# A bias product in an expert layer, contracted over 128 zero-padded partitions instead of 38

### Which function is being tuned?

```python
rh = relu(features @ router_w1 + router_b1)
expert_logits = softmax(rh @ router_w2 + router_b2)
top_w, top_i = top_k(expert_logits, 2)
routing_weights = softmax(top_w)
h1 = relu(einsum('bsd,edh->bseh', features, expert_w1) + expert_b1)
h2 = relu(einsum('bseh,ehf->bsef', h1, expert_w2) + expert_b2)
expert_out = einsum('bsef,efo->bseo', h2, expert_w3) + expert_b3
sel = take_along_axis(expert_out, top_i[:, :, :, None], axis=2)
combined = sum(sel * routing_weights[..., None], axis=2)
```

### Which lines change?

The two operands of the bias product are laid out over 128 partitions instead of 38. `b3_chosen` is cleared by a memset of its own, VectorE writes its first 38 partitions as before, and the product reads all 128. The waits for the constants count one memset more.

```diff
-        b3_hl = sb("b3_hl", [HD + NX, D], F32R)
-        b3_chosen = sb("b3_chosen", [HD + NX, NS], F32R)
+        b3_hl = sb("b3_hl", [128, D], F32R)
+        b3_chosen = sb("b3_chosen", [128, NS], F32R)
...
             nc.gpsimd.memset(b3_hl[:, :].bitcast(F32), 0.0).then_inc(s_const, 1)
+            nc.gpsimd.memset(b3_chosen[:, :].bitcast(F32), 0.0).then_inc(s_const, 1)
...
-            pool.wait_ge(s_const, 3)
+            pool.wait_ge(s_const, 4)
...
                 if u == 2:
-                    nc.tensor.matmul(out_bank, b3_chosen[:, j:j + 1].broadcast_to([HD + NX, SLOT]), b3_hl[:, :],
+                    nc.tensor.matmul(out_bank, b3_chosen[:, j:j + 1].broadcast_to([128, SLOT]), b3_hl[:, :],
                                      start=True, stop=False)
...
-            act.wait_ge(s_const, 3)
+            act.wait_ge(s_const, 4)
...
-            nc.vector.tensor_scalar(b3_chosen[:, :], expert_of, own_expert[:, 0:1], None, ALU.is_equal).then_inc(s_experts, 1)
+            nc.vector.tensor_scalar(b3_chosen[0:few, :], expert_of, own_expert[:, 0:1], None, ALU.is_equal).then_inc(s_experts, 1)
```

### What did one profiled run look like?

How to read it: one execution, slowest core, us unless ns; L and a number is a source line. 1 busy time by engine, 2 the same in 40 slices (tenths; PEclk the granted TensorE clock), 3 DMA queues, 4 the chain that set the end, 5 groups by cost and what they waited for, 6 DMA issues and landing times.

```text
span 926.8 us, 16182 instructions
## 1 busy us (share of the span) xinstructions
PE 797.8 (86%) x4706; PEld 671.0 (72%) x4706; DVE 486.0 (52%) x1640; ACT 226.9 (24%) x662; POOL 590.6 (64%) x604
## 2 busy tenths in 40 slices
PE   0669888887999999899799798999196999999996
PEld 0347565676699798689689777776195888888885
DVE  4845443445246555445456354996763555555552
ACT  1312211210322122122122211444001333333332
POOL 4177777777777777777777761701304677777764
PEclk9999999977899999799799799998556999999998
DMA  7774445333333333333333332353202444545543
GB/s 189 174 196 126 128 130 158 102 104 107 103 108 104 102 108 102 103 105 103 105 103 104 104 101 97 108 156 109 81 1 57 65 76 78 78 73 81 79 63 43
DMA packets 54898, 95.29 MB, mean 103 GB/s; under 512 B 10424, under 2 KB 38080, under 8 KB 54848
## 3 DMA queue, kind: packets, MB, share of 16 engines
q0 software_dynamic: 30720, 68.19, 31.2%
q1 hardware_dynamic: 20728, 22.95, 8.6%
q10 hardware_dynamic: 3400, 3.50, 1.2%
HBM read 73.94 MB, written 17.47 MB: 99 GB/s over the span
## 4 chain that ended last, share of the span: by engine, by line
PE 49%; POOL 25%; issue 12%; DVE 8%; DMA 3%; ACT 1%; POOLq 0%; SPq 0%; DVEq 0%; ACTq 0%
POOL ring L567 24%; PE ps_row L891 8%; PE ps_big L758 7%; PE ps_agg L668 7%; PE ps_agg L891 5%; PE ps_tr L891 3%; PE ps_big L869 3%; PE ps_row L887 2%; PE ps_row L813 2%; PE ps_row L767 2%; DMA resid<-in_x 1%; PE ps_big L725 1%; PE ps_att L869 1%; DMA ring<-xn_rows,src_g 1%; PE ps_row L850 1%
## 5 line engine op out<-in xcount | busy, mean ns | idle before, releaser
L567 POOL DMA_INDIRECT ring<-xn_rows,src_g x400 | 387.9, 970 | 150.5 <-issue 145.9
L668 PEld LDWEIGHTS ps_agg<-ring 125*128 125x128 f32 x1600 | 209.9, 208 | 57.3 <-issue 38.9
L668 PE MATMUL ps_agg<-ring 125*128 125x64 f32 x1600 | 212.4, 291 | 39.1 <-DMA ring<-xn_rows,src_g 35.2
L624 POOL DMA_INDIRECT out_rows<-cols,out_row x60 | 95.0, 1584 | 44.9 <-ACT cols L1063 40.6
L1151 DVE TENSOR_SCALAR ring<-win_iota,rel_g,w_g 125x64 f32<-125x64 f32 x412 | 103.7, 336 | 0.7
L610 POOL DMA_INDIRECT cols<-x_rows,gather_row x60 | 58.9, 981 | 60.6 <-DVE gather_row L1467 34.5
L891 PE MATMUL ps_row<-ew_hl,turned_hl 128*128 x540 | 85.4, 295 | 0.0
L891 PEld LDWEIGHTS ps_row<-ew_hl,turned_hl 128*128 128x128 f32 x540 | 70.3, 190 | 7.7
L1492 DVE TENSOR_TENSOR turned_hl<-ps_big,turned_hl 128x256 fp32r<-128x256 f32 x60 | 25.5, 425 | 78.1 <-ACT turned_hl L1055 78.0
L693 PE MATMUL ps_big<-mix_w,cols 128*125 128x512 f32 x100 | 53.7, 663 | 12.8 <-DMA cols<-arena 12.8
L1253 DVE BATCH_NORM_STATS2 st_g<-rows 125x6 f32<-125x256 f32 x50 | 21.3, 426 | 74.7 <-ACT rows L1006 45.1
(11 more groups left out here) (227 smaller groups left out, 1224.2 us busy)
## 6 DMA issues: line engine op xcount, KB each, us to landing
ring<-xn_rows,src_g POOLq DMA_INDIRECT x400, 2.8
raw<-in_ew SPq DMA_DIRECT2D x18, 256.0 KB, 2.7
cols<-arena SPq DMA_DIRECT2D x5, 625.0 KB, 4.3
resid<-in_x SPq DMA_DIRECT2D x5, 560.0 KB
x_rows<-rows SPq DMA_DIRECT2D x5, 560.0 KB
out_rows<-resid SPq DMA_DIRECT2D x5, 560.0 KB
xn_rows<-ring SPq DMA_DIRECT2D x3, 560.0 KB
cols<-in_eb SPq DMA_DIRECT2D x2, 768.0 KB, 7.3
```

The source lines that it names most:

```text
L567: nc.gpsimd.indirect_dma_start(out=msg_pad[:, c, :], out_offset=None, in_=xn_dram[:, :], in_offset=bass.IndirectOffsetOnAxis(ap=src_g[:, h ...
L624: nc.gpsimd.indirect_dma_start(out=out[:, :], out_offset=bass.IndirectOffsetOnAxis(ap=out_row[:, j:j + 1], axis=0), in_=given[:, j % GIVEN ...
L668: last = nc.tensor.matmul(ps_agg[:, q % 2, k * WIN:(k + 1) * WIN], msg[:, place * QC + c, k * 128:(k + 1) * 128], onehot[:, place * QC + c ...
```

### How long did it take before?

| | us |
|---|---|
| median of 3 runs | 932.58 (929.84 to 932.89) |
| the profiled execution's own time | 928.89 |
| its span in the profile | 926.8 |
| TensorE busy, matmul / weight load | 797.8 (86%) / 671.0 (72%) |
| GpSimd busy | 590.6 (64%) |
| VectorE busy | 486.0 (52%) |
| ScalarE busy | 226.9 (24%) |

### Faster or slower?

The edit saved 1.5% of the run time.

| us | before | after |
|---|---|---|
| median | 931.21 (4 runs, 928.86 to 932.89) | 916.25 (4 runs, 914.88 to 920.03) |
| span of the profiled execution | 926.8 | 913.3 |
| first gather of the expert loop starts | 696.4 | 696.5 |
| first scatter starts | 721.2 | 720.9 |
| last scatter starts | 919.8 | 906.5 |

The ratio is 0.9848 (95% interval 0.9828 to 0.9868). Of the 13.5 us by which the two spans differ, 13.0 lie between the first and the last scatter.

The account below looks back on a forecast made before the run. TensorE was taken to set the expert loop's pace, with GpSimd perhaps next: 23 us gain without its issue gap, 13 us (9.7 + 3.1) with it. Taking 15.5 us gave 917 us, 8 in 10 between 909 and 923 us.

Parts of the forecast that it names:

- The cause of the gain: Expert loop: the 38-row bias product loses the overlap of load and matmul on both sides, about 0.2 us each.
- Its price: Expert loop: a 128-row bias product takes 0.39 us from a turn, 3.37 to 2.98 us, 23 us from 59 turns.
- The way to the other side: Denser expert loop gets granted clock 0.91; 199 us grow by 20 us, kernel about 937 us; slower was given 0.02.
- GpSimd's issue of one gather and one scatter a turn: Expert loop: if the scatter costs 0.30 us of issue too, GpSimd's turn can't go below 3.18 us, leaving 13 us gain.
- the loop's sum: Expert loop at GpSimd's limit: 0.19 us gained in some 51 turns with both, 0.39 us in the other 8: 13 us.

### Why was the prediction right in its time, and wrong in what held the rest back?

**The cause of the gain was right.** It was said that the bias product over 38 partitions, among products over 128, loses the overlap of weight load and matmul on both sides, and that 128 partitions give it back. After the change the load of the product starts 0.11 us after the load before it and the next one 0.12 us later, against 0.32 and 0.31 us before. With only 64 of the padded 128 partitions read, the gaps are 0.33 and 0.31 us and the kernel takes 929.08 us, as long as the one before (ratio 0.9991, 0.9974 to 1.0008). So the gain comes from the contraction's width; the layout and the memset do nothing that shows. The Trainium skill, "TensorEngine Tiling (Array Packing)", Key Properties, says that changing the tiling mode drains the engine, and lists 64 and 128 rows as different modes under Available Configurations. The gaps fit that rule, some 0.2 us on either side of the product over 38 or 64 partitions, if such a product counts as another mode; no run here shows which mode it ran in.

**Its price was a little too high.** It was put at 0.39 us a turn, 23 us in all. Where TensorE is never idle (index loaded early, most gathers left out), the 59 turns take 189.0 us with 38 partitions and 168.1 us with 128: 20.9 us, 0.35 a turn. In the middle of the loop most turns differ by the 0.39 us foreseen (3.29 and 2.90 us), the last three by only 0.2.

**The clock held.** The way to the other side, a granted clock of 0.91 in the denser loop, did not come: it is 1.00 from 800 to 860 us before and after.

**What took part of the gain back was named wrongly.** The prediction let GpSimd's issue of one gather and one scatter a turn, 3.18 us, hold the turn up. That step failed: without 56 of the 60 gathers the loop of the changed kernel took 187.2 us from the first to the last scatter, against 185.6 us with them, though GpSimd then waited 111.3 us for results. It was TensorE's own sequencer. It reads the expert's index for layer 0 into a register only behind the turn's last transposes, which takes 0.47 us, and the weight loads run dry meanwhile. Before the change the stalls around the bias product gave the sequencer time to get ahead, and the idle there was 7.0 us; after it, 17.3 us, and 8.2 us with the stalls back (64 partitions). With the index loaded at the start of the turn that idle is gone, and the kernel takes 904.28 us instead of 916.25. The prediction had not seen this wait at all: it took the turn of 3.37 us for TensorE's work, since TensorE was busy for 59.71 of 60 us, yet with the same 38 partitions and the index loaded early the loop is 10.0 us shorter.

**The account.** From the first to the last scatter the loop took 198.6 us before and 185.6 us after. With the index loaded early, so that TensorE never idles, it took 188.6 us with 38 partitions, and 167.8 us with 128 (there without most gathers as well). So the shape gave 188.6 - 167.8 = 20.8 us, and TensorE's idle time in the loop rose from 198.6 - 188.6 = 10.0 to 185.6 - 167.8 = 17.8 us, which took 7.8 us back. The rest is the 13.0 us that the loop lost. The 17.8 us can't be split between the two limits, since they overlap: leaving out the gathers alone gained nothing, the early index alone 7.6 us, both together 17.8.

**Why the time came out all the same.** The prediction was 917 us, the measurement 916.25 us. The two limits lie close together: the late index left a turn of 3.15 us on average, and GpSimd's limit had been put at 3.18 us. For a turn with a gather that was right: with the index loaded early GpSimd issues almost without a pause, its gathers 3.18 us apart, and TensorE's weight loads wait 9.1 us for gathered rows. Mis-sized was the loop's sum, some 186 us for 59 turns: it gave the turns without a gather TensorE's 2.98 us, where GpSimd needs 1.89 (1.59 for the scatter and 0.30 of issue). With the index loaded early the loop took only 178.0 us, near the 176 us of 59 scatters of 1.59 us and 50 gathers of 0.99 us with 0.30 us of issue each. So GpSimd's limit was put some 8 us too high, the wait for the index made up for it, and the agreement is largely luck.

### What carries over to other kernels?

A small product among 128-partition products on a busy TensorE was better padded to 128 partitions than cut to what it needs: 38 partitions cost 0.35 us each time where TensorE set the pace, and with 64 the gaps and the kernel's time were the same as with 38. When a stall is removed from a pipeline, look at each engine's own sequencer too: a register load that was half hidden behind the stall may become the next wait, and it can often be moved ahead of work that is already queued. A limit on one engine's turn is to be counted over the whole loop, ends included, before it is taken for the loop's limit; two limits within a few per cent can only be told apart by taking one away.

### What did the hardware show beside this?

A register load that TensorE needs for the addresses of its next products took 303 ns in the median of the changed kernel (295 to 562), and 169 ns more until the value could be used; moving it gave about 12 us with 128 partitions and 13.5 us with 38. Some 4.8 us of that came from the start of the stage, where the granted clock rose from half to full 9.1 to 10.6 us after the first gather in the four kernels with the early index, and 15.7 to 17.9 us after it in the four with the late one. How much of the 4.8 us is the clock's and how much the waits' own is not separated. And GpSimd's closing drain took 5.78 us in all three kernels that issued only four gathers, 2.60 us in the five that issued all sixty; why is open.
